# One attention layer, eight batches: eight transposing blocks put directly behind value products, and a new order of the projection bank's uses

## The diff under test

Each transposing block moves from behind a multiple of four tiles to directly behind the value products of tile 6, 10 or 14. Projections stay at multiples of four tiles, in new places; the steps of ScalarE and VectorE that empty the bank, and the order of GpSimd's work, follow. The places of a batch's uses of `work`, as (g, t):

| use | before | after |
|---|---|---|
| q, k of the second half of the heads | (0,8) (0,12) | (0,0) (0,4) |
| v, two halves | (1,0) (1,4) | (0,12) (1,0) |
| transposes of `xhat`, next batch | (1,8) (1,12) | (1,10) (1,14) |
| q, k of the first half, next batch | (2,8) (2,12) | (2,0) (2,4) |
| transposes of `attn`, batch before | (3,0) (3,8) | (2,10) (3,6) |
| output projections, batch before | (3,4) (3,12) | (3,0) (3,12) |
| transposes of `pv_sb` | (0,0) (0,4) (2,0) (2,4) | (3,10) of the batch before, (0,6) (1,6) (2,6) |

The diff, cut to its core:

```diff
@@ -399,14 +399,13 @@
                                    ALU.mult).then_inc(xhat_ok, 1)
 
             def batch(i):
+                if live(i, B):
+                    split_qk(i, 2)
+                    split_qk(i, 3)
                 if live(i + 1, B):
                     inverse_root(i + 1, stats_ok, var_eps_ok, rstd_ok)
-                if live(i, B):
-                    split_qk(i, 2)
-                if live(i + 1, B):
                     normalise(i + 1)
                 if live(i, B):
-                    split_qk(i, 3)
                     if isinstance(i, int) and i == 0:
                         pool.wait_ge(bc_in, 32)
                     add_bo(i)
...
@@ -759,8 +758,10 @@
                                 take_b1()
                         if t == 3 and live(s - 1, UNITS):
                             take_max(s - 1, g)
-                        if g in (0, 2) and t in (1, 5) and live(i - 1, B):
-                            take_pv(UB * (i - 1) + g + t // 4, g + t // 4, i - 1)
+                        if g < 3 and t == 7 and live(i - 1, B):
+                            take_pv(UB * (i - 1) + g + 1, g + 1, i - 1)
+                        if (g, t) == (3, 11) and live(i, B):
+                            take_pv(UB * i, 0, i)
                         if live(i + 1, B):
                             if (g, t) == (0, 2):
                                 wait(dve, x_in[1], 16)
...
@@ -768,20 +769,20 @@
                                     wait(dve, x_in[2], 16)
                             if g == 0 and t in (2, 3, 4, 6):
                                 take_stats(i + 1, ((2, 3, 4, 6).index(t),), bn_ok)
-                            if (g, t) == (0, 7):
+                            if (g, t) == (0, 8):
                                 wait(dve, bn_ok, i + 2)
                                 columns(i + 1)
                                 mean_variance(i + 1, stats_ok)
                             if (g, t) == (1, 0):
                                 bias_columns(i + 1)
-                            if (g, t) in ((1, 9), (1, 13)):
-                                take_x(i + 1, int((g, t) == (1, 13)))
+                            if (g, t) in ((1, 11), (1, 15)):
+                                take_x(i + 1, int((g, t) == (1, 15)))
                         if live(i - 1, B):
-                            if (g, t) in ((3, 1), (3, 9)):
-                                take_attn(i - 1, int((g, t) == (3, 9)))
-                            if (g, t) in ((3, 5), (3, 13)):
+                            if live(i, B) and (g, t) in ((2, 11), (3, 7)):
+                                take_attn(i - 1, g - 2)
+                            if (g, t) in ((3, 1), (3, 13)):
                                 take_x1(i - 1, int((g, t) == (3, 13)))
-                        if live(i - 1, B) and (g, t) == (2, TILES - 1):
+                        if live(i - 1, B) and (g, t) == (2, 0):
                             value_bias_columns(i - 1)
                         if not live(i, B):
                             if (g, t) == (0, 0):
...
@@ -791,8 +792,8 @@
                                 mean_variance(0, stats2_ok)
                             if (g, t) == (0, 8):
                                 normalise(0, range(T), rstd2_ok, x2_turned, xhat2_ok)
-                            if (g, t) in ((0, 13), (1, 5)):
-                                take_y(0, int(t == 5), 0, work)
+                            if (g, t) in ((0, 13), (1, 1)):
+                                take_y(0, g, 0, work)
 
             def columns2(j, par):
 
...
@@ -969,32 +970,19 @@
                                 pe.wait_ge(bias_ok, 3)
                             if (g, t) == (1, 0):
                                 pe.wait_ge(w_lo_ok, 4)
-                        if t % G == 0:
-                            project(i, g, t)
-                        if g in (0, 2) and t in (0, 4) and live(i - 1, B):
-                            u = UB * (i - 1) + g + t // G
-                            if t == 4:
-                                wait(pe, attn_ok, u)
-                            elif g == 0:
-                                wait(pe, x1_ok, 2 * i - 2)
-                                wait(pe, qk_ok, 4 * i + 2 if live(i, B) else 0)
-                            elif live(i + 1, B):
-                                wait(pe, xm_lo_ok, 2 * i + 4)
-                            elif live(i, B):
-                                wait(pe, v_next_ok, 2 * B)
-                            else:
-                                wait(pe, ym_lo_ok, 2)
-                            turn_pv(u)
-                        if not live(i, B) and (g, t) in ((0, 12), (1, 4)):
-                            wait(pe, attn_ok, UB * B - 2)
-                            wait(pe, ym_lo_ok, int(t == 4))
-                            turn_y(0, int(t == 4), work)
                         if t == 2 and live(s - 1, UNITS):
                             turn_max(s - 1, (g + 1) % 2, g)
                         if t == 2 and live(s - 3, UNITS):
                             sum_values(s - 3, (g + 1) % UB, T - 1, i if g == 3 else i - 1)
                         if t in (6, 10, 14) and live(s - LAG, UNITS):
                             sum_values(s - LAG, (g + LAG) % UB, (t - 6) // G, i if g >= LAG else i - 1)
+                        if t % 2 == 0:
+                            project(i, g, t)
+                            turn(i, g, t)
+                        if not live(i, B) and (g, t) in ((0, 12), (1, 0)):
+                            wait(pe, attn_ok, UB * B - 2)
+                            wait(pe, ym_lo_ok, g)
+                            turn_y(0, g, work)
 
             def hidden_bias(m):
 
```

More of the change, by code:

```diff
@@ L509, in batch @@
                         if live(i, B):
[L510 to L513, removed]
+                            if (g, t) in ((0, 0), (0, 4)):
+                                take_qk(i, 2 + ((g, t) == (0, 4)))
+                            if (g, t) in ((0, 12), (1, 0)):
+                                take_v(i, g)
                         if live(i + 1, B):
[L515 to L520, removed]
-                        if not live(i, B) and (g, t) in ((0, 12), (1, 4)):
-                            take_y(0, int(t == 4), 0, work)
+                            if (g, t) in ((1, 10), (1, 14)):
+                                take_x(i + 1, int((g, t) == (1, 14)))
+                            if (g, t) in ((2, 0), (2, 4)):
+                                take_qk(i + 1, int((g, t) == (2, 4)))
+                        if live(i, B) and live(i - 1, B) and (g, t) in ((2, 10), (3, 6)):
+                            take_attn(i - 1, g - 2)
+                        if not live(i, B) and (g, t) in ((0, 12), (1, 0)):
+                            take_y(0, g, 0, work)
             def weight_hi(n):
@@ L1012, in project @@
                 if live(i, B):
-                    if (g, t) == (0, 8):
+                    if (g, t) == (0, 0):
                         wait(pe, qk_ok, 4 * i + 2)
-                        wait(pe, attn_ok, UB * i - 2)
+                        wait(pe, x1_ok, 2 * i - 2)
+                        wait(pe, attn_ok, UB * i - 3)
                         project_qk(i, 2)
-                    if (g, t) == (0, 12):
+                    if (g, t) == (0, 4):
                         wait(pe, qk_ok, 4 * i + 3)
                         project_qk(i, 3)
+                    if (g, t) == (0, 12):
+                        wait(pe, qk_ok, 4 * i + 4)
+                        wait(pe, attn_ok, UB * i - 2)
+                        project_v(i, 0)
                     if (g, t) == (1, 0):
-                        wait(pe, qk_ok, 4 * i + 4)
-                        project_v(i, 0)
-                    if (g, t) == (1, 4):
                         wait(pe, v_next_ok, 2 * i + 1)
@@ L1026, in project @@
                 if live(i + 1, B):
[L1027 to L1033, removed]
+                    if (g, t) == (2, 0):
                         wait(pe, xm_lo_ok, 2 * i + 4)
-                        wait(pe, attn_ok, UB * i)
                         project_qk(i + 1, 0)
-                    if (g, t) == (2, 12):
+                    if (g, t) == (2, 4):
                         wait(pe, qk_ok, 4 * i + 5)
@@ L1041, in project, with turn @@
                     if (g, t) == (3, 0):
+                        wait(pe, at_lo_ok, 2 * i - 1)
+                        project_out(i - 1, 0)
+                    if (g, t) == (3, 12):
+                        wait(pe, at_lo_ok, 2 * i)
+                        wait(pe, attn_ok, UB * i + 1)
+                        project_out(i - 1, 1)
+            def turn(i, g, t):
+                if live(i - 1, B):
+                    if (g, t) == (0, 6):
+                        if live(i, B):
+                            wait(pe, qk_ok, 4 * i + 4)
+                        else:
+                            wait(pe, x1_ok, 2 * i - 2)
+                            wait(pe, attn_ok, UB * i - 3)
```

(34 more changed lines are left out.)

## What the kernel has to compute

```python
xn = layernorm(x, ln1_w, ln1_b) * (1 + scale_a[:, None]) + shift_a[:, None]
q, k, v = heads(xn @ wq + bq), heads(xn @ wk + bk), heads(xn @ wv + bv)
attn = softmax(einsum('bhqd,bhkd->bhqk', q, k) / sqrt(16), axis=-1)
x = x + (merge(einsum('bhqk,bhkd->bhqd', attn, v)) @ wo + bo)
xn = layernorm(x, ln2_w, ln2_b) * (1 + scale_f[:, None]) + shift_f[:, None]
return x + (gelu(xn @ w1 + b1) @ w2 + b2)
```

## The kernel as it stood

| what | value |
|---|---|
| profiled execution, its own time | 730.31 us |
| its span | 728.2 us |
| mean granted TensorE clock | 0.962 |
| PE (TensorE) busy | 699.7 us, 96% |
| DVE (VectorE) busy | 486.2 us, 67% |
| ACT (ScalarE) busy | 445.5 us, 61% |
| POOL (GpSimd) busy | 273.3 us, 38% |

### Profiler output for the unedited kernel

How to read it: one execution, slowest core, us unless ns; L and a number is a source line. 1 busy time by engine, 2 the same in 40 slices (tenths; PEclk the granted TensorE clock), 3 DMA queues, 4 the chain that set the end, 5 groups by cost and what they waited for, 6 DMA issues and landing times.

```text
span 728.2 us, 13984 instructions
## 1 busy us (share of the span) xinstructions
PE 699.7 (96%) x4304; PEld 429.2 (59%) x4304; DVE 486.2 (67%) x937; ACT 445.5 (61%) x830; POOL 273.3 (38%) x234
## 2 busy tenths in 40 slices
PE   7999999999999999999999999999999999999997
PEld 7865434445444444444444544534378999999996
DVE  4167697887888888879788788788233545445410
ACT  3202677767777776867776777777954454445542
POOL 3563207306215223420630620310054566646653
PEclk8675799999999999999999999999999999999999
DMA  8322331222112211222122212220000000000001
GB/s 308 100 59 70 128 78 47 52 66 58 46 48 59 69 45 44 62 66 49 44 59 65 53 44 56 63 60 2 3 1 1 30 30 7 22 29 29 29 1 58
DMA packets 25143, 38.93 MB, mean 53 GB/s; under 512 B 6646, under 2 KB 10012, under 8 KB 25116
## 3 DMA queue, kind: packets, MB, share of 16 engines
q1 hardware_dynamic: 22876, 32.82, 17.4%
q10 hardware_dynamic: 2240, 5.77, 2.0%
HBM read 8.67 MB, written 4.19 MB: 18 GB/s over the span
## 4 chain that ended last, share of the span: by engine, by line
PE 77%; DVE 12%; issue 5%; ACT 1%; SPq 1%; POOL 1%; DMA 1%; DVEq 1%; ACTq 0%
PE work L848 14%; PE scores L848 12%; PE pv L916 12%; PE shifted L952 12%; PE scores L934 8%; DVE neg_max L754 7%; PE shifted L1129 6%; PE pv L1129 3%; PE scores L1129 3%; PE work L905 1%; PE work L867 1%; ACT probs L497 1%; SPq L310 1%; DVE at_lo L636 1%; PE pv L1004 1%
## 5 line engine op out<-in xcount | busy, mean ns | idle before, releaser
L754 DVE TENSOR_REDUCE neg_max<-scores 128x1 f32<-128x512 f32 x512 | 330.5, 683 | 89.3 <-PE scores L934 88.6
L497 ACT ACTIVATE probs<-shifted 128x512 f32<-128x512 f32 x504 | 276.7, 601 | 78.3 <-PE shifted L952 75.9
L934 PE MATMUL scores<-k_stack,q_stack 48*128 48x512 f32 x512 | 199.7, 473 | 12.8 <-DVE neg_max L754 9.5
L952 PE MATMUL shifted<-q_stack,k_stack 50*128 50x512 f32 x504 | 195.7, 459 | 0.1
L952 PEld LDWEIGHTS shifted<-q_stack,k_stack 50*128 50x128 f32 x504 | 81.2, 186 | 126.4 <-ACT probs L497 106.0
L916 PE MATMUL pv<-probs,v_ones 128*32 128x512 f32 x1024 | 137.3, 608 | 0.8 <-ACT probs L497 0.7
L433 POOL TENSOR_TENSOR q_stack<-probs,q_stack 128x512 fp32r<-128x512 f32 x64 | 82.8, 1299 | 99.7 <-ACT probs L573 94.7
L934 PEld LDWEIGHTS scores<-k_stack,q_stack 48*128 48x128 f32 x512 | 81.1, 191 | 33.3 <-DVE neg_max L754 25.6
L570 ACT ACTIVATE q_stack<-scores,b_now 128x512 fp32r<-128x512 f32 x64 | 44.1, 690 | 87.0 <-PE scores L848 87.0
L342 POOL TENSOR_TENSOR rstd<-mean_var,eps 128x4 f32<-128x4 f32 x16 | 3.2, 201 | 169.1 <-DVE mean_var L600 169.1
L356 POOL TENSOR_TENSOR q_hi<-q_lo,zero 128x512 fp32r<-128x512 f32 x16 | 16.6, 1039 | 95.9 <-ACT q_lo L460 95.9
(11 more groups left out here) (171 smaller groups left out, 1182.3 us busy)
## 6 DMA issues: line engine op xcount, KB each, us to landing
q_stack<-q_hi SPq DMA_DIRECT2D x128, 64.0 KB, 2.3
k_stack<-k_hi SPq DMA_DIRECT2D x128, 64.0 KB, 2.2
q_stack<-q_lo SPq DMA_DIRECT2D x64, 64.0 KB, 2.3
k_stack<-k_lo SPq DMA_DIRECT2D x64, 64.0 KB, 2.3
out_dram<-resid ACTq DMA_DIRECT2D x8, 512.0 KB, 2.7
probs<-in_L_cond_w_dram SPq DMA_DIRECT2D x2, 1024.0 KB, 9.5
resid<-in_x_dram SPq DMA_DIRECT2D x1, 2048.0 KB, 7.8
resid<-in_x_dram SPq DMA_DIRECT2D x1, 1536.0 KB, 14.8
```

Of the source, the lines that this page charges most:

```text
L497: act.activation(probs[:, kt % 2, h, :], bank[:, :], ACT.Exp, scale=float(HD) ** -0.5).then_inc(exp_ok, 1)
L754: dve.tensor_reduce(neg_max[:, g % 2, col:col + 1], score_bank(g, t)[:, :], AX.X, ALU.max, negate=True).then_inc(max_ok, 1)
L934: pe.matmul(score_bank(g, t)[:, :], q_stack[rows, g, pair, P * qt:P * qt + P], k_stack[rows, g, pair, :], start=True, stop=True).then_inc( ...
L952: pe.matmul(shifted_bank(i, slot, t)[:, :], k_stack[rows, slot, pair, P * kt:P * kt + P], q_stack[rows, slot, pair, :], start=True, stop=T ...
```

## A guess before measuring

TensorE was taken to bound intervals with a projection, VectorE the others. Transpose savings, mostly uncollectable, plus the new order, less two short gaps, gave about 1.2 us a batch: 732 - 9 = 723 us, range 712 to 734.

## On the chip

Run time went up by 6.5%.

The changed kernel takes 778.12 us (median of four runs, 776.94 to 782.40) against 731.99 us before. The ratio is 1.065, with a 95% interval of 1.0617 to 1.0683. The predicted range was 712 to 734 us, so the time lies far outside it, on the other side.

A forecast was written before the change was run, and what follows sets the result against it.

The forecast's parts named there:

- VectorE's room: Attention loop: VectorE busy about 55 us of a 58.8 us batch, so it has just 3.7 us a batch to give.
- The floor of an interval: Between value products: 2.75 us with nothing wedged in is four VectorE reductions, so 2.91 us with a block falls only to 2.75.
- A saving of 0.3 to 0.4 us of TensorE time a block: Transposes behind value products: full-array work follows full-array work; eight blocks save some 2.8 us a batch, mostly not collectable.
- A gain from the new order: Next batch's statistics and one normalisation of values fall into intervals with a projection, where VectorE had time; no size given.
- the net of everything: All gains less the short gaps: about 1.2 us a batch, some 9 us over eight batches.
- The two short gaps: Low half of xhat and a normalisation of values needed sooner; at worst TensorE stalls 1 us each a batch, 738 us.

## Review

### Why the prediction was wrong

**The main cause.** Putting the transposing blocks directly behind the value products takes away the cover that they had. In the middle of an interval, with two tiles of scores queued ahead of it, a block of 0.59 us costs at most 0.16 us (an interval of 2.91 us with it, 2.75 without), since VectorE reduces those two tiles meanwhile. Directly behind eight value products it makes TensorE's absence from the scores 1.58 us long, followed by four tiles in one run for which there are three banks. Two of the eight blocks also stand only two tiles ahead of a projection that needs the same bank emptied, and TensorE waits for that; these two alone make 3.91 of the 7.62 us a batch that the place costs. The number that shows the place to be the cause: with the new order kept and only the eight blocks put back two tiles behind the value products, the kernel took 722.22 us, 56 us less than the changed kernel and 7.5 us less than the kernel before (ratio 0.988, interval 0.983 to 0.993).

**VectorE's room was mis-sized.** The prediction had TensorE and VectorE bound the loop in turn, with VectorE busy for about 55 of 58.8 us a batch, from 64 reductions at 683 ns and an estimated 11 us of small work. So VectorE had, it said, just 3.7 us to give (its own figures leave 58.8 - 43.7 - 11 = 4.1). The trace of the kernel before has it busy for 247.25 / 5 = 49.4 us and idle for 9.4. The durations were right: the small instructions add up to 11.4 us there. It is the sum that overstates: four reductions in a row took 2.47 us, 0.62 each, as the next starts before the recorded end of the one before. The Trainium skill says, on the page "VectorE: DVE Perf Modes", section "The DRAIN you can't avoid", that the next operation does not start until the pipeline is empty, and that one which is not held starts earlier. The recorded windows in these traces overlap, and for a sum the measured 0.62 us counts.

**The floor of an interval: the step that failed.** The prediction read an interval with nothing wedged in, 2.75 us, as four reductions of 0.69 us, and concluded that an interval with a block could only fall, from 2.91 towards 2.75. The chain of that interval in the kernel before says something else:

```profile
95.40 1.00 PE pv L916 x8
96.40 0.43 PE shifted L952
96.83 0.05 PE scores L934
96.87 0.02 issue
96.90 0.70 DVE neg_max L754
97.60 0.04 issue
97.64 0.49 PE scores L934
```

It reads: value products 1.00, the first pair of products 0.48, one reduction 0.70, the product that waited for it 0.49, with small hand-overs between. VectorE is not busy throughout: it idles 0.25 us ahead of these reductions, and TensorE waits 0.34 us for the first of them. That is TensorE's absence plus one trip round the ring of three banks, and the equality with four reductions is chance. Read so, whatever lengthens the absence is added in full: 2.75 plus 0.59 is 3.34 us, and in the changed kernel five of the six intervals with such a block and no short gap measured 3.33 to 3.50 us. The sixth took 3.91 us; its chain also waits for ScalarE. The chain was in the trace of before.

**A saving of 0.3 to 0.4 us of TensorE time a block: about half of that, and none of it collected.** The prediction took value products and transposes both for full-array work; the rows show the value products on tiles of 128 by 32 and the transposes on 128 by 128. The block takes 0.59 us in the chain in either place. What a break in the run of paired products costs can be read as well: the first pair behind other work took 0.42 to 0.43 us in the chain, the next one 0.23 to 0.24, so one break fewer is worth some 0.2 us, an estimate from these rows. The Trainium skill says, on the page "TensorEngine Tiling (Array Packing)", section "Key Properties", that a change of tiling mode drains TensorE; that the 0.2 us is this drain, no run here shows. It brought nothing, since TensorE then waited for the ring. With three blocks moved directly behind value products from the middle of their intervals, together with the steps that empty the bank, a batch grew by 2.41 us (740.19 us in place of 722.22); with these steps held still, by 1.78 us.

**A gain from the new order: there.** The prediction named it and gave it no size of its own. With the blocks in the middle of their intervals the new order took 57.44 us a batch against 58.85, a gain of 1.41 us. That this is near the 1.2 us a batch forecast as the net of everything is luck. That small VectorE work moved into intervals with a projection is the likely reason; it was not tested by itself.

**The two short gaps: named, but priced at half.** The prediction put the danger at 1 us for each and the time at 738 us. With only these two blocks put directly behind value products, and the other six in the middle of their intervals, the kernel took 752.15 us: 29.9 us more than with all eight in the middle, and 3.91 us a batch, 2 us each. TensorE waited 1.4 us for a normalisation of values and 1.2 us for the low half of xhat, and each block's 0.59 us now lay in an interval that already held a projection, while the intervals that they left stayed as long as they were (3.09 us both ways, and 3.06 against 3.07). The prediction counted the wait and not the move.

**The sum.** Per batch: 1.41 us gained by the order, 3.91 lost in the short gaps, 2.41 by three blocks directly behind with time enough after them, 1.30 by the last three, which is what remains of the measured difference. That makes 6.21 us a batch, or 31 us over the five middle batches. The profiled executions differ by 47.1 us in all: 4.7 us ahead of batch 1 (106.17 against 101.51 us), 7.5 us in batch 1, 31.1 us in batches 2 to 6, and 3.9 us from batch 7 on. The start of batch 1 lay anywhere from 97.7 to 106.8 us in the kernels with the new order, and in the first 80 us the mean granted clock of these kernels ranged from 0.64 to 0.79, so that part isn't given to the change.

### What to carry to other kernels

Where a ring of banks couples two engines, put other work of the producer behind as many tiles as the consumer needs to cover it, and break long runs with it; two kinds of other work side by side add up to one absence, and the ring of three banks here did not cover it. Before taking a floor from an interval, write down what each piece of it waits for: a chain of absence, fill, one reduction and one product can have the length of four reductions and obey another law. And when an item moves, price the interval that it enters and the one that it leaves, for the second may give nothing back.

### What the hardware showed that was not expected

- Moving four transposes of 0.59 us by one or two tiles changes the next interval as well as its own. With a block behind tile 8 of unit 0, the interval from the value products of tile 10 to the next ones took 3.95 us, with the block at tile 7 4.29 us, and 4.76 us when the steps that empty the bank moved as well. With the block at tile 6 and those steps unmoved it took 4.00 us: there the block's own interval had taken the delay.
- A VectorE copy of 128 by 4 numbers, `qk_bias_now`, took 0.44 us before and 1.78 us after. Each time it ended within 0.04 us of the end of the GpSimd instruction beside it (449.03 and 449.01 us in the changed kernel). It cost nothing here: the interval that holds it took 4.15 us before and 4.16 us after. Why the two end together was not tested.
- Most intervals repeat from batch to batch within 0.03 us, for instance 6.00 to 6.02 us from the value products of (1,14) in batches 2 to 6 of the changed kernel, so one profile separates effects of 0.1 us a batch that the times of whole runs, with 3 us or more between the lowest and the highest, do not.
- The ring can't simply be made longer here: the kernel's three banks for scores, three for shifted, and one each for pv and work are eight. The Trainium skill gives eight banks per partition on the page "PSUM — Partial Sum Buffer", section "Specifications (TRN2)"; no run here tried another split of them.
